# A two-layer adaLN transformer on one core: the expert stage's load order and shared sum, and several heads to a PSUM bank in the second attention

### What does this kernel compute?

```
h = layernorm(x) * (1 + ca) + sa
x = x + ga * attention0(h)       # 16 heads of 8, relative positions
h = layernorm(x) * (1 + cb) + sb
x = x + gb * ffn0(h)
h = layernorm(x) * (1 + ca) + sa # second layer, modulation of its own
x = x + ga * attention1(h)
h = layernorm(x) * (1 + cb) + sb
x = x + gb * ffn1(h)

ffn0(x):   shared = mean over 2 shared experts of gelu(x @ sW1 + sb1) @ sW2 + sb2
           w      = softmax of the two largest gates, 0 elsewhere        # [token, 8 experts]
           out    = shared + sum over 8 experts e of w[:, e] * (gelu(x @ W1[e] + b1[e]) @ W2[e] + b2[e])
attention1(x): scores = (q * hd**-0.5) @ k.T, causal; attn = softmax(scores)   # 16 half-heads of 8
           out = (attn[first half] - lam * attn[second half]) @ v, RMS norm per head, @ Wo.T
```

### What does the change do?

There are three edits.

1. SP in the experts: `loads(ahead)` is issued ahead of `spread_weights(b)`; the small `modv` load leaves `loads` and is issued behind the spread, as `load_mod0`.
2. DVE in the experts: `shared(b)` stands ahead of `merge(ahead)`.
3. Layer-1 attention: the 16 max units become 11 items and the 16 exp units 11 items. Where a block has 128 columns four heads share a bank, where it has 256 two heads do. The mask comes first in the bank, for all its heads in one matmul that reads the mask again for each head. Maxima are negated by DVE's reduction itself. Two copies go from DVE to ACT: `out_sb` (now behind ACT's third exponential) and `neg_max` (now ahead of its last one). The order of PE, with 11 steps to a group in place of 16, is written anew.

```
 def both(b, ahead, behind):            # SP
+    if ahead is not None:
+        loads(ahead)
     spread_weights(b)
     if ahead is not None:
-        loads(ahead)
+        load_mod0(ahead)
...
                                        # DVE
+    shared(b)
     if ahead is not None:
         merge(ahead)
-    shared(b)
...
-        UNITS = NB * GH
+        MAX_ITEMS = [(0, 0, 4), (1, 0, 2), (1, 2, 2)] + [(ib, h, 1) for ib in (2, 3) for h in range(GH)]
+        EXP_ITEMS = [(jb, h, 1) for jb in (0, 1) for h in range(GH)] + [(2, 0, 2), (2, 2, 2), (3, 0, 4)]
+        NM, NU = len(MAX_ITEMS), len(EXP_ITEMS)
...
-                nc.tensor.matmul(dst[:, j0:S], k_h1[k][:, h, j0:j0 + P], q_h1[k][:, h, j0:S], start=True, stop=False,
-                nc.tensor.matmul(dst[:, j0:j0 + P], identb[:, :], mask_t_low, start=False, stop=True,
+                nc.tensor.matmul(dst[:, :, 0:P], identb[:, :], mask_t_low.unsqueeze(1).broadcast_to([P, heads, P]),
+                                 start=True, stop=False, skip_group_check=True)
+                for x in range(heads):
+                    mm = nc.tensor.matmul(dst[:, x, :], k_h1[k][:, h0 + x, j0:j0 + P], q_h1[k][:, h0 + x, j0:S],
+                                          start=False, stop=(x == heads - 1), skip_group_check=True)
...
-                for s in range(UNITS):
+                for s in range(NU):
                     if ahead is not None:
-                        for _ in range(min(2 - s % 2, UNITS - m)):
-                            max_unit(*ahead, m)
+                        for _ in range(min(2 if s < 4 else 1, NM - m)):
+                            max_item(*ahead, m)
                             m += 1
-                    exp_unit(g, k, s)
+                    exp_item(g, k, s)
                     if s == 1 and not first:
                         values(g - 1, (k - 1) % H1_BUFS, NB - 1)
-                    if s % GH == 1 and s > GH:
-                        values(g, k, s // GH - 1)
-                    if s == 11 and ahead is not None:
+                    for jb in range(NB - 1):
+                        if s == UP_TO[jb] + (1 if jb < 2 else 0):
+                            values(g, k, jb)
+                    if s == 9 and ahead is not None:
                         turn_maxima(ahead[0])
...
+                    ve.tensor_reduce(row_max1[:, h0:h0 + heads, ib], src, AX_X, ALU.max, negate=True
...
+            def group(g, k, first=False, last=False):       # ACT
+                for u in range(NU):
+                    exp_item(g, k, u)
+                    if u == 2 and not first:
+                        sums(g - 1)
+                    if u == NU - 2 and not last:
+                        negated(g + 1)
```

More of the change, by code:

```diff
@@ L1714, in build @@
         h1_stored = Count("h1_stored")
-        UNITS = NB * GH
+        MAX_ITEMS = [(0, 0, 4), (1, 0, 2), (1, 2, 2)] + [(ib, h, 1) for ib in (2, 3) for h in range(GH)]
+        EXP_ITEMS = [(jb, h, 1) for jb in (0, 1) for h in range(GH)] + [(2, 0, 2), (2, 2, 2), (3, 0, 4)]
+        NM, NU = len(MAX_ITEMS), len(EXP_ITEMS)
+        UP_TO = [1 + max(u for u, item in enumerate(EXP_ITEMS) if item[0] == jb) for jb in range(NB)]
         def following(g, k, r):
@@ L1746, in h1_t, with max_item @@
         def h1_t(pe):
-            def max_unit(n, k, r, m):
-                h, ib = m // NB, m % NB
-                dst = bank[EXP_BANKS + m % MAX_BANKS]
+            def max_item(n, k, r, m):
+                ib, h0, heads = MAX_ITEMS[m]
+                i0, w = ib * P, (ib + 1) * P
+                dst = bank[EXP_BANKS + (NM * k + m) % MAX_BANKS][:, 0:heads * w].rearrange("p (h n) -> p h n", h=heads)
                 if m == 0:
                     pe.wait_ge(h1_loaded[k].sem, h1_loaded[k].at((2 * LOAD_DMAS + 16) * (r + 1)))
[L1753 to L1758, removed]
+                pe.wait_ge(h1_max_used.sem, h1_max_used.at(NM * n + m - MAX_BANKS + 1))
+                nc.tensor.matmul(dst[:, :, i0:w], identb[:, :], mask_low.unsqueeze(1).broadcast_to([P, heads, P]),
+                                 start=True, stop=False, skip_group_check=True)
+                for x in range(heads):
+                    mm = nc.tensor.matmul(dst[:, x, :], q_h1[k][0:KM, h0 + x, i0:w], k_h1[k][0:KM, h0 + x, 0:w],
+                                          start=False, stop=(x == heads - 1), skip_group_check=True)
+                mm.then_inc(h1_max_ready.sem, 1)
             def turn_maxima(n):
@@ L1824, in h1_v, with row_maxima @@
             ve = nc.vector
[L1826 to L1831, removed]
+            def row_maxima(n, k):
+                for m, (ib, h0, heads) in enumerate(MAX_ITEMS):
+                    w = (ib + 1) * P
+                    v.wait_ge(h1_max_ready.sem, h1_max_ready.at(NM * n + m + 1))
+                    src = bank[EXP_BANKS + (NM * k + m) % MAX_BANKS][:, 0:heads * w].rearrange("p (h n) -> p h n", h=heads)
+                    ve.tensor_reduce(row_max1[:, h0:h0 + heads, ib], src, AX_X, ALU.max, negate=True
+                                     ).then_inc(h1_max_used.sem, 1)
@@ L1833, in negatives @@
             def negatives(n, k):
-                v.wait_ge(h1_max_used.sem, h1_max_used.at(UNITS * (n + 1)))
+                v.wait_ge(h1_max_used.sem, h1_max_used.at(NM * (n + 1)))
                 ve.tensor_copy(max_pad1[:, :, KM:KM + GH].rearrange("p t h -> p h t"), row_max1[:, :, :]).then_inc(h1_padded.sem, 1)
[L1837 to L1840, removed]
@@ L1851, in group @@
-            def group(g, k, r, first=False):
+            def group(g, k, r):
                 ahead = following(g, k, r)
                 if ahead is not None:
[L1854 to L1859, removed]
+                    row_maxima(ahead[0], ahead[1])
                     negatives(ahead[0], ahead[1])
@@ L1870, in h1_v @@
                                    identb[KM:KM + GH, KM + h:KM + h + 1].broadcast_to([GH, S])).then_inc(h1_init, 1)
-            for h in range(GH):
-                row_maxima(0, h)
+            row_maxima(0, 0)
             negatives(0, 0)
             for k in range(H1_BUFS):
-                group(k, k, 0, first=(k == 0))
+                group(k, k, 0)
             with v.Fori(1, NG // H1_BUFS - 1) as r:
@@ L1881, in h1_v, with h1_a, exp_item, sums @@
                 group(H1_BUFS * r + k, k, r)
-            sums(NG - 1)
[L1884 to L1892, removed]
+        def h1_a(act):
+            def exp_item(g, k, u):
+                jb, h0, heads = EXP_ITEMS[u]
+                w = S - jb * P
+                if h0 == 0:
+                    act.wait_ge(h1_pv_done.sem, h1_pv_done.at(NB * g + jb - 1))
+                act.wait_ge(h1_exp_ready.sem, h1_exp_ready.at(NU * g + u + 1))
+                nc.scalar.activation(prob_h1[jb % 2][:, h0:h0 + heads, jb * P:S],
+                                     bank[(NU * k + u) % EXP_BANKS][:, 0:heads * w].rearrange("p (h n) -> p h n", h=heads),
+                                     ACT.Exp, scale=SCALE).then_inc(h1_exp_used.sem, 1)
+            def sums(g):
+                act.wait_ge(h1_pv_done.sem, h1_pv_done.at(NB * (g + 1)))
+                act.wait_ge(h1_stored.sem, h1_stored.at(16 * g))
+                nc.scalar.copy(out_sb1[:, :], out_bank[:, :]).then_inc(h1_copied.sem, 1)
+            def negated(n):
+                act.wait_ge(h1_turned.sem, h1_turned.at(n + 1))
+                act.wait_ge(h1_neg_max.sem, h1_neg_max.at(n))
+                nc.scalar.copy(neg_max1[KM:KM + GH, :], bank[6][KM:KM + GH, :]).then_inc(h1_negated.sem, 1)
+            def group(g, k, first=False, last=False):
[5 more added lines that the diff above has]
+                        negated(g + 1)
+            negated(0)
+            for k in range(H1_BUFS):
+                group(k, k, first=(k == 0))
+            with act.Fori(1, NG // H1_BUFS - 1) as r:
+                for k in range(H1_BUFS):
+                    group(H1_BUFS * r + k, k)
+            for k in range(H1_BUFS):
+                group(NG - H1_BUFS + k, k, last=(k == H1_BUFS - 1))
+            sums(NG - 1)
```

30 lines of the change are left out of this document (16 added, 14 removed).

### Where does the old version spend its time?

One profiled execution on the slowest core, in us unless ns is written; L12 is line 12 of the kernel. 1 busy time (PEld: TensorE's weight loads), 2 busy tenths in 40 slices (PEclk: granted clock), 3 DMA queues, 4 the chain that ended last, 5 costly groups with the idle time before them and its releaser, 6 DMA issues. The chain is left out here.

```text
span 2650.3 us, 51680 instructions
## 1 busy us (share of the span) xinstructions
PE 2286.8 (86%) x17274; PEld 1338.0 (50%) x17274; DVE 1618.7 (61%) x2775; ACT 1324.9 (50%) x2282; POOL 704.4 (27%) x573
## 2 busy tenths in 40 slices
PE   3663999999999999999975999999999299999577
PEld 2331777777777777777742444444444144444232
DVE  3894777777777777777744243443442478888354
ACT  1220666566666565656642454455544055555454
POOL 1444444444444444443401122212222100000000
PEclk9775999999999999999986999999999599999799
DMA  4443111111111111111102112122211222222221
GB/s 167 141 143 108 31 37 37 37 37 37 36 33 33 34 33 33 37 37 37 33 22 67 60 40 76 60 87 87 79 36 64 69 72 84 83 83 75 86 77 40
DMA packets 94926, 163.61 MB, mean 62 GB/s; under 512 B 18120, under 2 KB 44242, under 8 KB 93586
## 3 DMA queue, kind: packets, MB, share of 16 engines
q1 hardware_dynamic: 94866, 162.82, 19.5%
HBM read 102.37 MB, written 60.41 MB: 61 GB/s over the span
## 5 line engine op out<-in xcount | busy, mean ns | idle before, releaser
L1112 ACT ACTIVATE prob<-pair,neg_max_h 128x640 f32<-128x640 f32 x512 | 407.0, 795 | 391.0 <-DVE neg_max_h L1012 391.0
L1012 DVE TENSOR_REDUCE neg_max_h<-pair 128x1 f32<-128x640 f32 x512 | 419.5, 819 | 276.2 <-PE pair L936 271.1
L889 PE MATMUL turn<-ident,prob 128*128 128x128 f32 x2048 | 504.9, 278 | 16.1 <-ACT prob_t L1120 9.0
L889 PEld LDWEIGHTS turn<-ident,prob 128*128 128x128 f32 x2048 | 287.3, 140 | 125.5 <-issue 95.6
L1120 ACT COPY prob_t<-turn 128x512 f32<-128x512 f32 x512 | 297.7, 581 | 95.6 <-PE turn L889 93.9
L1588 PE MATMUL pair<-hid,down_w 128*128 128x512 f32 x640 | 307.1, 626 | 29.4 <-DVE moe L1373 25.2
L1072 POOL TENSOR_TENSOR a_full<-rot_c,rot_s 128x512 f32<-128x512 f32 x128 | 162.5, 1269 | 613.0 <-DVE rot_s L1002 613.0
L1891 ACT ACTIVATE prob_h<-pair 128x256 f32<-128x256 f32 (+3 forms) x512 | 205.7, 436 | 195.2 <-PE pair L1778 188.5
L1514 ACT ACTIVATE hid<-pair,up_b 128x512 f32<-128x512 f32 x320 | 200.8, 690 | 124.9 <-PE pair L1568 124.6
L1019 DVE TENSOR_TENSOR prob<-prob 128x128 f32<-128x128 f32 x512 | 256.7, 501 | 0.7 <-ACT prob L1112 0.7
L1830 DVE TENSOR_REDUCE row_max<-pair 128x1 f32<-128x128 f32 (+3 forms) x512 | 221.4, 485 | 56.4 <-PE pair L1757 52.0
(11 more groups left out here) (265 smaller groups left out, 4322.6 us busy)
## 6 DMA issues: line engine op xcount, KB each, us to landing
vx_d<-vx SPq DMA_DIRECT2D x16, 1024.0 KB, 4.8
o_d<-out_sb SPq DMA_DIRECT2D x64, 256.0 KB, 2.0
w_all<-w_d SPq DMA_DIRECT2D x8, 2048.0 KB, 7.1
val<-vx_d SPq DMA_DIRECT2D x32, 256.0 KB, 6.6
val_h<-vx_d SPq DMA_DIRECT2D x32, 256.0 KB
qs_d<-part_q SPq DMA_DIRECT2D x48, 128.0 KB
ks_d<-part_k SPq DMA_DIRECT2D x48, 128.0 KB
num<-o_d SPq DMA_DIRECT2D x24, 256.0 KB
```

The costliest lines, as they stand in the source:

```text
L889: return nc.tensor.transpose(turn_bank[:, jb * P:(jb + 1) * P], prob[s % 4][:, c0:c0 + P], ident[:, :])
L1012: nc.vector.tensor_reduce(neg_max[par][:, s:s + 1], pair[:, S - (ib + 1) * P:2 * S - ib * P], AX_X, ALU.max, negate=True).then_inc(max_don ...
L1112: nc.scalar.activation(prob[s % 4][:, :], pair[:, S - (ib + 1) * P:2 * S - ib * P], ACT.Exp, bias=neg_max[par][:, s:s + 1]).then_inc(exp_d ...
```

### How fast was the old version?

| | |
|---|---|
| median of three runs | 2649.91 us |
| the profiled execution's own time | 2652.1 us |
| its span, first to last instruction | 2650.3 us |
| busy in the span: PE, DVE, ACT, POOL | 86%, 61%, 50%, 27% |
| mean granted TensorE clock | 0.936 of full |
| experts, about | 1380 to 2075 us |
| layer-1 attention, about | 2110 to 2475 us |

### What did the forecast say?

PE was taken as the bound: stalled for the shared sum in the experts, then slow-clocked, and waiting in a ring with DVE in layer 1. Gains 38.6 + 23.6 = 62.2 us gave 2588 us, range 2560 to 2616.

### Faster or slower?

| | before | after |
|---|---|---|
| median | 2651.01 us (2646.68 to 2653.76, 4 runs) | 2590.44 us (2589.38 to 2591.40, 4 runs) |
| span of the profiled execution | 2650.3 us | 2588.7 us |
| layer-1 attention, first product to the first `num` load behind it | 2109.81 to 2477.86 us | 2072.90 to 2417.92 us |

The account below looks back on a forecast made before the run.

Parts of the forecast that it names:

- The stalls go: Experts: PE's seven waits for DVE's shared sum vanish, 25.2 us plus 1.1 us of unrecorded tails.
- The clock stays: Experts: without the stalls PE's clock should not fall during expert 2's seven products, 12.3 us more.
- The loads land 2.2 us early: Experts: loads issued earlier land by 1600.2 at the latest, the merge wants them at 1602.5.
- The gelu, covered by 0.7 us: Experts: ACT's gelu of expert 3 has its first quarter at 1607.0, PE wants it at 1607.7.
- `modn`, covered by 0.8 us: Experts: with `modn` now last in the queue, `xn` ends near 1609.5, PE wants it at 1610.3; tightest cover.
- PE's own 8.92 us: Layer-1 attention: PE's summed work per group, from 14336 columns (5.98 us), `values` (2.70) and the turn (0.24).
- rival 3: Layer 1 at PE's bound: ACT hands back banks quicker, period 9.3 us, 2557 us in all; chance 0.12.
- Layer 1, a period of 10.3 us: Layer-1 attention: a group takes 10.3 us instead of 11.06, gaining 23.6 us over 31 groups.
- the walk: Layer 1: item-by-item timeline of one group on PE, ACT and DVE, giving 10.3 us with new waits for ACT.
- Rival 1: Layer 1 gets no shorter because ACT's longer steps give the gain back, 2611 us; chance 0.16.
- rival 2: Layer 1: the repeated mask streams slowly, 2.6 us more per group, 2670 us in all; chance 0.05.
- rival 4: Experts: the stall moves to a late `modn` or merge, 15 us left of 38.6, 2611 us; chance 0.07.

Follow-up runs that it names:

- e3: Kernel before with only the SP change, the next sequence's loads issued ahead of the spread weights: 2612.11 us, ratio 0.986.
- e1: Kernel before with both expert edits (load order on SP, shared sum first on DVE), layer 1 as it was: 2611.61 us, ratio 0.9865.
- e5: Kernel before with 16 unused bf16 products of 512 columns put ahead of PE's wait for the shared sum: 2642.31 us, ratio 0.9976.
- e4: Kernel before with only the DVE change, shared sum ahead of the merge, loads where they were: 2632.33 us, ratio 0.9935.
- e10: Changed kernel with an unused 2048 KB DRAM copy between `w_all` and `modn` on SP's queue: 2596.69 us, ratio 0.981.
- e7: Changed kernel with ACT's `out_sb` copy behind the second exponential instead of the third: 2580.71 us, ratio 0.9739.
- e6: Changed kernel with the two layer-1 copies, `out_sb` and `neg_max`, back on DVE: 2597.42 us, ratio 0.9802.
- e9: Kernel before with both expert edits, old separate layer-1 products, the two copies on ACT and negation in the reduction: 2629.31 us, ratio 0.9935.

### Why was the prediction right?

- *The stalls go (26.3 us).* Shown: no wait for `moe`, and e3 and e1 give 38 us.
- *The clock stays (12.3 us).* Right in kind and size: all seven products of expert 2 take 3.60 us, e5 shows the clock as a price of its own (12.3 us less 4.5 of fill, 7.7 measured), and e1 gives 38.3 us where the whole term is 38.6. The clock also falls at another place of the turn, behind the router, before and after. The prediction doesn't mention it, and it costs some 0.3 us each time (last section).
- *The loads land 2.2 us early.* 3 us by e3. The merge began 0.67 us behind the shared sum, as forecast.
- *The gelu, covered by 0.7 us.* Its first quarter is done at 1599.84 + 0.69 = 1600.53, PE wants it at 1600.81: 0.3 us. e4 shows what it costs uncovered.
- *`modn`, covered by 0.8 us.* It landed 2.5 us ahead of the bound that I took: `xn` ends at 1599.12 + 1.37 = 1600.49 and its product starts at 1603.40, so the cover is 2.9 us. By this, e10's 5.6 - 0.8 us leave 1.9 of waiting; 1.77 and the tail were found.
- *What I credited wrongly.* Both expert edits were given the gain together; edit 1 alone has it, and edit 2 moves the merge behind the shared sum at the cost of cover for the gelu.
- *PE's own 8.92 us.* The sum is a little short: 14336 columns at 0.22 us for 512 are 6.16 us and not 5.98. With that the period comes to 10.4 or 10.5, and the bound of rival 3 to 9.5 in place of 9.3.
- *Layer 1, a period of 10.3 us.* Measured 10.41, gain 23.0 us in the stage against 23.6. The two waits in front of the sixth and ninth exp items are where the walk put them (0.42 and 0.48 us in it; 0.46 on PEld and 0.36 on PE in the profile), and e7 shows that the first is `out_sb`'s doing.
- *What the walk did not say.* That the copies pay only beside the merge (e6, e9). In the walk they stood as a relief of DVE; in e9 the same relief makes the kernel 17.7 us slower.
- *Rival 1* fell (10.41 against 11.13), *rival 2* by the 0.22 us of the merged mask, *rival 3* because ACT gives banks back too late (e7 comes down to 10.20 once it gives one back earlier), *rival 4* by e10: it is real, but not reached.

### What carries over to other kernels?

When an engine stands for a wait, look first at what its releaser had been waiting for: an order of loads, one queue away, was the whole of a 38 us gain, and the reordering on the engine itself brought half of that alone and nothing measurable on top. Moving small copies to a half-idle engine is no relief by itself: if that engine hands back the only two banks that PE writes, each copy sits in front of a bank, and pays off only once the items are fewer. Place such a copy by the item that it delays; one exponential earlier was worth 9.7 us, more than having moved it.

### What did the runs show of the hardware?

- The clock falls behind the router's tiny matmuls too, with PE recorded busy all the time, and such a fall can be nearly free. In the changed kernel the router's products of 8 columns end at 1568.08, and two windows of 5 us there (us, PE busy, PEld, DVE, ACT, POOL, granted clock, DMA share, GB/s) have mean clocks of 0.84 and 0.82:

```profile
1565.49:1570.49 5.00, 5.00 (x22) 3.55 (x21) 2.13 (x8) 1.60 (x3) 0.00 (x0) 0.84 0.15 54
1570.49:1575.49 5.00, 5.00 (x11) 2.04 (x10) 3.85 (x10) 2.33 (x4) 2.39 (x2) 0.82 0.00 0
```

  Here are the 16 records behind it in this turn, then in one without the fall:

```profile
1568.08 8.83 PE L1593 MATMUL pair<-hid,down_w 128*128 128x512 f32 x16
1576.74 0.60 PE L1617 MATMUL turn<-ident,w_tok 128*8 128x128 f32 x4
```

```profile
1791.81 3.70 PE L1593 MATMUL pair<-hid,down_w 128*128 128x512 f32 x8
...
1796.62 3.69 PE L1593 MATMUL pair<-hid,down_w 128*128 128x512 f32 x8 [1.11 <-ACT hid L1519]
...
1800.15 0.60 PE L1617 MATMUL turn<-ident,w_tok 128*8 128x128 f32 x4
```

  At full clock PE gets there early and waits 1.11 us for ACT's gelu. To the next product it is 1576.74 - 1568.08 = 8.66 us with the fall and 1800.15 - 1791.81 = 8.34 without: 0.3 us, where the records alone would say 1.6. Whole turns, from one shared sum to the next, take 74.50 to 74.69 us with this fall and 74.36 or 74.37 without (the short first turn left out). So lost clock is not lost time where PE would have waited. The kernel before has this fall in three turns, e1 in three, the changed kernel in four, e5 in five, always right behind the router. That the tiny products are its cause was not tried, and why it comes in some turns only stays open.
- The same DVE instruction, `xn`, takes 1.37 us when a GpSimd add is under way as it starts (rows at 1598.60 and 1599.12 above) and 0.55 us when none is (e3, and the row of e10). In all ten such places of the two kernels it ends 0.28 to 0.29 us behind the end of the add: here 1599.12 + 1.37 = 1600.49 against 1598.60 + 1.60 = 1600.20. The Trainium skill, "SBUF — State Buffer", section on the two sides of SBUF, says that the two engines share a port pair, and that for DVE instructions in a two-port mode or with two SBUF inputs, whichever engine starts first holds it for its whole instruction while the other is blocked. The trace agrees in that `xn` waits out the add; whether `xn` is of these kinds no run here shows.
